# Graph attention in two shares: elementwise work of the second share moved to later tiles, a longer last block, last group summed in halves

## What was changed

On VectorE the inverse of group g (0 to 4) goes from behind tile 4g+3 to behind tile 4g+9 and the finish from behind 4g+5 to behind 4g+11. On ScalarE the elu parts go from behind tile 4g+4 to behind 4g+9, and the norm of group g from behind 4g+10 to behind 4g+14 (that of group 4 behind all tiles). The last block has 7 tiles instead of 5. The last group is summed as two halves of 256 columns in two banks, and projected, inverted and finished in halves, with VectorE making the positive parts of the second half. The norms of a late group stand ahead of the next group's copy of sums. The flag's matmul goes into the first share and its copy to the start of the second.

```diff
--- before.py
+++ after.py
@@ -46,9 +46,10 @@
 PARTS = ((0, 3), (3, NB))
 NC = len(PARTS)
 DEEP = 9
-LATE = 5
+LATE = 7
+AHEAD = 9
 BANK_OF = (4, 0, 1, 2, 3, 5, 6, 7)
-FLAG_PAIR = PAIRS - 3
+FLAG_TILE = 20
 EARLY = 6
 PLAIN = 5
 WARM = 6
@@ -235,6 +236,7 @@
             "acc_done", "projected", "linv_ready", "exp_ready", "elu_ready", "y_ready"))
         chain, var_ready, var_step, rstd_ready, shift_ready, out_act, out_dve, out_done = (sem(n) for n in (
             "chain", "var_ready", "var_step", "rstd_ready", "shift_ready", "out_act", "out_dve", "out_done"))
+        end_positive = sem("end_positive")
         late_parts, late_var, late_root, late_rstd, late_shift, normed_act, normed_dve = (
             sem(n) for n in ("late_parts", "late_var", "late_root", "late_rstd", "late_shift", "normed_act", "normed_dve"))
 
@@ -280,12 +282,19 @@
         def acc_of(g):
             return banks[:, BANK_OF[g], :]
 
+        def last_acc(h):
+
+            return banks[:, (BANK_OF[GROUPS - 1], BANK_OF[0])[h], 0:2 * P]
+
+        flag_ps = banks[0:1, BANK_OF[NB], 0:1]
+        ends = banks[:, 0:4:3, 0:D + 1]
+
         def spread_at(g):
             return banks[:, (4, 6, 7, 4, 6)[g], :] if g < NB else acc_of(g)
 
         def slot(g):
 
-            return 2 if g == GROUPS - 1 else g % 2
+            return g % 2
 
         def slots(g):
             return banks[:, 2 * slot(g):2 * slot(g) + 2, :].rearrange("p a (b c) -> p (a b) c", b=2)
@@ -539,6 +548,20 @@
                     last = nc.scalar.activation(positive(g)[:, n, :], slots(g)[:, n, 0:D], ACT.Relu,
                                                 scale=linv[:, GROUP * g + n:GROUP * g + n + 1])
                 last.then_inc(late_parts, 1)
+
+            def last_sums(h):
+                act.wait_ge(acc_done, GROUPS + h)
+                nc.scalar.copy(sums_of(GROUPS - 1)[:, 2 * P * h:2 * P * (h + 1)],
+                               last_acc(h)).then_inc(sums_act, 1)
+
+            def last_exp():
+
+                act.wait_ge(linv_ready, GROUPS + 1)
+                t = TILES - 2
+                nc.scalar.activation(y[:, t, :], ends[:, 0, 0:D], ACT.Exp, scale=linv[:, t:t + 1]).then_inc(late_parts, 1)
+                act.wait_ge(end_positive, 1)
+                nc.scalar.activation(y[:, t + 1, :], ends[:, 1, 0:D], ACT.Exp, scale=linv[:, t + 1:t + 2]
+                                     ).then_inc(late_parts, 1)
 
             def late_norm(g, h):
                 act.wait_ge(late_shift, 2 * (g - NB) + h + 1)
@@ -630,23 +653,25 @@
             sums_off(0)
             for j in range(2, TILES):
                 second_share(j)
-                if j % 4 == 0 and j // 4 <= NB:
-                    elu_parts(j // 4 - 1)
-                if j % 4 == 2 and 2 <= j // 4 <= NB + 1:
-                    norm(j // 4 - 2)
+                if j % 4 == AHEAD % 4 and j >= AHEAD and (j - AHEAD) // 4 < NB:
+                    elu_parts((j - AHEAD) // 4)
+                if j % 4 == (AHEAD + 5) % 4 and j >= AHEAD + 5 and (j - AHEAD - 5) // 4 < NB - 1:
+                    norm((j - AHEAD - 5) // 4)
+            norm(NB - 1)
             sums_off(NB)
             late_elu_parts(NB, 0)
             late_elu_parts(NB, 1)
+            late_norm(NB, 0)
+            late_norm(NB, 1)
             sums_off(NB + 1)
-            late_norm(NB, 0)
             late_elu_parts(NB + 1, 0)
-            late_norm(NB, 1)
             late_elu_parts(NB + 1, 1)
-            sums_off(GROUPS - 1)
+            last_sums(0)
             late_norm(NB + 1, 0)
+            late_norm(NB + 1, 1)
             late_elu_parts(GROUPS - 1, 0)
-            late_norm(NB + 1, 1)
-            late_elu_parts(GROUPS - 1, 1)
+            last_sums(1)
+            last_exp()
             late_norm(GROUPS - 1, 0)
             late_norm(GROUPS - 1, 1)
 
@@ -858,6 +883,37 @@
                     last = nc.vector.bn_stats(stats[:, t, :], y[:, t, :])
                 chained(last)
                 for t in two:
+                    last = nc.vector.bn_aggr(mv[:, t, :], stats[:, t, :])
+                last.then_inc(late_var, 1)
+
+            def last_invert(h):
+                g = GROUPS - 1
+                dve.wait_ge(projected, GROUPS + h)
+                total = slots(g)[:, 0:2, D] if h == 0 else ends[:, :, D]
+                chained(nc.vector.tensor_scalar(linv[:, pair(g, h)], total, TINY, None, ALU.max))
+                nc.vector.reciprocal(linv[:, pair(g, h)], linv[:, pair(g, h)]).then_inc(linv_ready, 1)
+
+            def last_positive():
+                g, t = GROUPS - 1, TILES - 2
+                dve.wait_ge(linv_ready, GROUPS + 1)
+                nc.vector.tensor_scalar(positive(g)[:, 3, :], ends[:, 1, 0:D], linv[:, t + 1:t + 2], 0.0, ALU.mult, ALU.max
+                                        ).then_inc(end_positive, 1)
+                dve.wait_ge(late_parts, 2 * (GROUPS - NB))
+                nc.vector.tensor_scalar(positive(g)[:, 2, :], ends[:, 0, 0:D], linv[:, t:t + 1], 0.0, ALU.mult, ALU.max
+                                        ).then_inc(end_positive, 1)
+                dve.wait_ge(end_positive, 2)
+                chained(nc.vector.tensor_tensor(positive(g)[:, 2:4, :], positive(g)[:, 2:4, :], x_sb[:, pair(g, 1), :],
+                                                ALU.add))
+
+            def last_finish():
+                yh = y[:, pair(GROUPS - 1, 1), :]
+                dve.wait_ge(late_parts, 2 * (GROUPS - NB) + 1)
+                chained(nc.vector.scalar_tensor_tensor(out=yh, in0=yh, scalar=1.0, in1=positive(GROUPS - 1)[:, 2:4, :],
+                                                       op0=ALU.min, op1=ALU.add))
+                for t in (TILES - 2, TILES - 1):
+                    last = nc.vector.bn_stats(stats[:, t, :], y[:, t, :])
+                chained(last)
+                for t in (TILES - 2, TILES - 1):
                     last = nc.vector.bn_aggr(mv[:, t, :], stats[:, t, :])
                 last.then_inc(late_var, 1)
 
@@ -939,31 +995,32 @@
                     find_bad()
             with dve.Fori(PLAIN, PAIRS) as q:
                 first_share(q)
+            dve.wait_ge(bad_summed, 1)
+            nc.vector.tensor_copy(flag[0:1, :], flag_ps).then_inc(flag_ready, 1)
             second_share(0)
             second_share(1)
             sums_off()
             for j in range(2, TILES):
                 second_share(j)
-                if j % 4 == 3 and j // 4 < NB:
-                    invert(j // 4)
-                if j % 4 == 1 and 1 <= j // 4 <= NB:
-                    finish(j // 4 - 1)
-                if j == 2 * FLAG_PAIR + 2:
-                    dve.wait_ge(bad_summed, 1)
-                    nc.vector.tensor_copy(flag[0:1, :], acc_of(0)[0:1, 0:1]).then_inc(flag_ready, 1)
+                if j % 4 == AHEAD % 4 and j >= AHEAD and (j - AHEAD) // 4 < NB:
+                    invert((j - AHEAD) // 4)
+                if j % 4 == (AHEAD + 2) % 4 and j >= AHEAD + 2 and (j - AHEAD - 2) // 4 < NB:
+                    finish((j - AHEAD - 2) // 4)
             invert(NB)
             late_finish(NB, 0)
             late_finish(NB, 1)
             late_norm(NB, 0)
+            late_norm(NB, 1)
             invert(NB + 1)
-            late_norm(NB, 1)
             late_finish(NB + 1, 0)
             late_finish(NB + 1, 1)
             late_norm(NB + 1, 0)
-            invert(GROUPS - 1)
+            last_invert(0)
             late_norm(NB + 1, 1)
             late_finish(GROUPS - 1, 0)
-            late_finish(GROUPS - 1, 1)
+            last_invert(1)
+            last_positive()
+            last_finish()
             late_norm(GROUPS - 1, 0)
             late_norm(GROUPS - 1, 1)
 
@@ -1068,7 +1125,22 @@
                 for c in range(NC):
                     weighted(j, u, c, last)
 
+            def late_half(j, h):
+
+                g = GROUPS - 1
+                first = (g - NB) * BANK + 2 * P * h
+                if j == 0 and h == 1:
+                    pe.wait_ge(sums_act, 1)
+                last = nc.tensor.matmul(last_acc(h), feats(j),
+                                        late_ring(j)[:, first:first + 2 * P], start=j == 0, stop=j == TILES - 1)
+                if j == TILES - 1:
+                    last.then_inc(acc_done, 1)
+                return last
+
             def late_weighted(j, g):
+                if g == GROUPS - 1:
+                    late_half(j, 0)
+                    return late_half(j, 1)
                 ins = nc.tensor.matmul(acc_of(g), feats(j), late_ring(j)[:, (g - NB) * BANK:(g - NB + 1) * BANK],
                                        start=j == 0, stop=j == TILES - 1)
                 if j == TILES - 1:
@@ -1091,14 +1163,20 @@
                     pe.wait_ge(sums_act, 4)
                 if g > NB:
                     pe.wait_ge(sums_act, 4 + g - NB)
-                if slot(g) == 2:
-                    pe.wait_ge(flag_ready, 1)
-                elif g - 2 >= NB:
```

(34 more changed lines are left out.)

## What the kernel has to compute

```python
def gat(x, adj, W, a):
    h = x @ W
    e = (h @ a[:D, 0])[:, None] + (h @ a[D:, 0])[None, :]
    e = jnp.where(e > 0, e, 0.01 * e)
    attention = jax.nn.softmax(jnp.where(adj > 0, e, -1e12), axis=1)
    return jax.nn.elu(attention @ h)

x = _layernorm(x + first_attention(x, adj, ...))
x = _layernorm(x + gat(x, adj, W, a))
```

## The kernel as it stood

| | |
|---|---|
| time, median of 3 runs | 446.83 us (446.4 to 447.8) |
| the profiled execution: its own time, its span | 448.4 us, 446.5 us |
| TensorE busy | 416.6 us (93%) |
| VectorE busy | 337.8 us (76%) |
| ScalarE busy | 340.7 us (76%) |
| mean granted TensorE clock | 0.981 |
| TensorE idle before L1072 (second share's matmuls), waiting for VectorE's masks | 3.0 us |
| VectorE idle before L811 into deep_ring (its masks), waiting for ScalarE's excesses | 14.7 us |
| ScalarE idle before L554 (elu parts), waiting for VectorE's inverse | 10.2 us |

### One profiled run, no edit

The page is one execution under the profiler, slowest core; times in us unless marked ns, Lnnn a source line. Parts: engine busy times, 40 slices in busy tenths (PEclk is TensorE's granted clock), DMA queues, the critical chain, the costliest instruction groups (busy, mean ns, idle before and its releaser), DMA issues.

```text
span 446.5 us, 5522 instructions
## 1 busy us (share of the span) xinstructions
PE 416.6 (93%) x1817; PEld 257.2 (58%) x1817; DVE 337.8 (76%) x610; ACT 340.7 (76%) x428; POOL 74.8 (17%) x93
## 2 busy tenths in 40 slices
PE   7847999999999999989989999999999999998991
PEld 5735887888878787864444444444444444443340
DVE  1775789898898989867866676676767777779756
ACT  2564688888988898889597878778787878888654
POOL 1450002020220202032300000000000044445013
PEclk9988899999999999999999999999999999999997
DMA  8987999999999989800000000000000000000001
GB/s 269 410 327 260 341 397 408 408 410 407 409 408 409 381 311 377 298 2 0 0 0 1 1 0 0 0 1 0 0 0 1 0 12 13 25 23 23 23 21 54
DMA packets 26940, 71.82 MB, mean 161 GB/s; under 512 B 2328, under 2 KB 11806, under 8 KB 26910
## 3 DMA queue, kind: packets, MB, share of 16 engines
q1 hardware_dynamic: 26896, 71.44, 42.2%
q10 hardware_dynamic: 14, 0.00, 0.0%
HBM read 69.34 MB, written 2.10 MB: 160 GB/s over the span
## 4 chain that ended last, share of the span: by engine, by line
PE 67%; DVE 20%; ACT 8%; issue 2%; DMA 1%; POOL 1%; SPq 0%; POOLq 0%; DVEq 0%
PE banks L1059 26%; PE banks L1017 26%; DVE deep_ring L811 6%; PE banks L1004 6%; PE banks L1072 5%; DVE mask L672 4%; ACT deep_ring L503 2%; DVE ring L811 2%; PE banks L1032 1%; ACT y L554 1%; ACT ring L557 1%; DVE stats L844 1%; DMA x_sb<-in_x 1%; PE banks L991 1%; ACT store L456 1%
## 5 line engine op out<-in xcount | busy, mean ns | idle before, releaser
L1017 PE MATMUL banks<-ring,feat 128*128 128x512 f32 x512 | 129.3, 405 | 1.5 <-ACT ring L465 1.5
L1059 PE MATMUL banks<-ring,feats_all 128*128 128x512 f32 x300 | 129.3, 592 | 1.2 <-DVE ring L811 1.2
L811 DVE SCALAR_TENSOR_TENSOR ring<-ring,store 128x1536 f32<-128x1536 f32 x65 | 94.2, 1491 | 39.2 <-ACT ring L503 39.2
L503 ACT ACTIVATE ring<-grow_a,minus,fac 128x1536 f32<-128x1536 f32 x64 | 92.8, 1453 | 23.7 <-PE banks L1059 22.2
L1017 PEld LDWEIGHTS banks<-ring,feat 128*128 128x128 f32 x512 | 96.3, 194 | 21.3 <-ACT ring L465 1.7
L1059 PEld LDWEIGHTS banks<-ring,feats_all 128*128 128x128 f32 x300 | 56.8, 190 | 72.8 <-issue 64.8
L1072 PE MATMUL banks<-deep_ring,feats_all 128*128 128x512 f32 x180 | 79.9, 596 | 3.0 <-DVE deep_ring L811 3.0
L456 ACT COPY store<-banks 128x2048 uint16<-128x2048 uint16 x31 | 57.8, 1864 | 26.5 <-PE banks L1004 26.5
L465 ACT CAST ring<-store 128x1024 fp32r<-128x1024 uint8 x62 | 63.2, 1048 | 4.0 <-PE banks L1017 1.9
L811 DVE SCALAR_TENSOR_TENSOR deep_ring<-deep_ring,store 128x1536 f32<-128x1536 f32 x30 | 51.4, 1745 | 14.7 <-ACT deep_ring L503 14.7
L736 DVE CAST ring<-store 128x1024 fp32r<-128x1024 uint8 x66 | 45.0, 687 | 20.6 <-ACT store L456 16.4
(11 more groups left out here) (148 smaller groups left out, 304.6 us busy)
## 6 DMA issues: line engine op xcount, KB each, us to landing
store<-in_adj SPq DMA_DIRECT2D x78, 512.0 KB, 7.7
adj_sb<-in_adj SPq DMA_DIRECT2D x50, 512.0 KB, 8.1
x_sb<-in_x SPq DMA_DIRECT2D x4, 512.0 KB, 6.0
out_x<-y SPq DMA_DIRECT2D x5, 256.0 KB, 2.1
out_x<-y SPq DMA_DIRECT2D x6, 128.0 KB, 1.7
store<-in_L_gnn_W_fc SPq DMA_DIRECT2D x1, 64.0 KB, 1.8
store<-in_L_gnn_W SPq DMA_DIRECT2D x1, 64.0 KB, 2.1
store<-in_L_gnn_b_fc ACTq DMA_DIRECT2D x2, 0.5 KB
```

The lines of the kernel that those rows point to most:

```text
L503: nc.scalar.activation(to, source, ACT.Relu, bias=minus1[:, :], scale=fac[:, j:j + 1]).then_inc(excess_ready, 1)
L811: nc.vector.scalar_tensor_tensor(out=r, in0=r, scalar=1.0, in1=m, op0=ALU.add, op1=ALU.mult).then_inc(weights_ready, 1)
L1017: last = nc.tensor.matmul(acc[:, g % 2, :], feat[:, 2 * q + b, part, :], ring1[:, n, b * GROUP * P:(b + 1) * GROUP * P], start=(q == 0 and ...
L1059: ins = nc.tensor.matmul(acc_of(g), feats(j), ring[u][c][:, at_:at_ + BANK], start=j == 0, stop=last)
```

## A guess before measuring

VectorE and ScalarE pace TensorE through a handshake in the second share. Plus 10 us to the last mask, plus 3.4 for matmuls, plus 2.5 for order, minus 3 for the tail: plus 13 us, 459.5 us, range 452 to 466.

## Measured

Change in run time: +3.7%.

The changed kernel takes 462.9 us (median of six runs) against 446.6 us in the same comparison. Five of its runs lie between 461.9 and 464.4 us; the sixth took 617.9 us at a mean granted clock of 0.657, the slow state, and the ratio, 1.0368 with a 95% interval of 1.0331 to 1.0404, goes by the other five. It is 16.3 us slower.

A forecast was written before the change was run, and what follows sets the result against it.

The forecast's parts named there:

- The main cause: Second share: inverse moves six tiles, elu parts five, so both follow one tile; VectorE idles 3.77 us instead of 2.14.
- The period and the last mask: Second share: VectorE's period goes from about 11.8 to 14.9 us (13.4 first group); last mask ends near 434 us.
- plus 10 us: Second share: last mask ends near 434 us instead of near 424; the flag wait of 1.6 us lies within.
- The strongest objection: Second share: VectorE's free lead over tiles 2 to 9 (9 us) carries all five groups, giving 442 us; faster 0.05.
- Four more matmuls, 3.4 us: Behind the last mask: TensorE has 14 instead of 10 matmuls of 0.86 us, plus 3.4 us.
- The order, 2.5 us: Behind the last mask: ScalarE normalizes group 5 before copying group 6's sums, so projections wait, plus 2.5 us.
- The tail, minus 3 us: End of the kernel: summing the last group in halves shortens what follows, minus 3 us.

## Looking back

### Why the prediction was right, and where its terms missed

**The main cause, as forecast.** In the second share (the second pass over the 32 tiles) ScalarE makes an excess for each tile and VectorE turns it into a mask; in between they finish the groups summed before, and there they work in step: ScalarE's elu parts wait for VectorE's inverse, and VectorE's next mask waits for the excess that ScalarE makes behind the elu parts. Before, the elu parts stood one tile behind the inverse, so VectorE had one excess in hand and was idle for 2.14 us in each group. The change moved the inverse by six tiles and the elu parts by only five. Both now follow the same tile, as the prediction said; VectorE has nothing in hand, and it is idle for 3.80 us; the norm, now right behind the next excess, costs it another 1.31 us. The distance between two inverses grew from 11.80 to 14.87 us. These two waits, the long one in all five groups and the short one in all but the first, are the main cause of the slowdown. With the elu parts one tile later (and the norms back at two tiles behind the next elu parts) and all the rest of the change kept, the distance was 11.80 us again and the kernel took 448.95 us instead of 462.9. With the elu parts one tile earlier in the kernel before, the norms right behind the next excess, and nothing else of the change, it took 460.6 us against 446.8. With only the norms one tile later in the changed kernel, the short wait was gone and the long one stayed: 13.47 us between inverses, and 456.3 us in a single run. The Trainium skill, page "PSUM — Partial Sum Buffer", section "Engine vs sequencer instructions", says that the queues of ScalarE and VectorE are strict FIFO; the trace agrees: ScalarE stood idle for 5.08 us before the elu parts while excesses for which it needed no inverse came behind them in its program.

**The period and the last mask.** The prediction said that VectorE's period becomes 14.9 us, 13.4 for the first group: measured 14.87 and 13.47. It put the last mask at 434 us, 10 us later than before; measured from the start of the second share, it was 9.9 us later (92.1 against 82.2 us), and VectorE's busy time in those stretches was 64.8 and 64.7 us. All of the difference is waiting. With elu parts and norms moved back into their old distances the same stretch took 78.2 us, 4 us less than before. The rest of the change thus gains 4 us here (the wait of 1.6 us for the flag is gone, and no run separates the other parts), and the two waits cost 14 us, not 10: 8.3 us from the distance between inverse and elu parts, 5.6 us from the place of the norm. The prediction's plus 10 us, which counted the flag's wait in, was the net of the two.

**The strongest objection.** The prediction named as the way to a faster kernel that the lead of VectorE over its first tiles, made before the first inverse, carries all five groups, so that TensorE never waits. The lead was there: TensorE waited for no mask until 396 us. But a loss of 3 us in each group used it up, and then TensorE waited 13.0 us in eight places, where it had waited 3.0 us.

**The terms behind the last mask missed.** The prediction summed plus 3.4 us for four more matmuls, plus 2.5 us for the order of norms and copies, and minus 3 us for the shorter tail: plus 2.9 us. It gave no working for the 2.5 and the 3. Measured from the last mask to the last norm: plus 5.5 us, 25.7 instead of 20.2.

- *Four more matmuls, 3.4 us: not additive.* In the changed kernel the end is paced by ScalarE, which copies the sums of a group before TensorE can project them. With a block of five tiles instead of seven in the changed kernel, the four copies stood the same distances apart (8.33, 4.23, 5.10 us), the stretch from the last mask to the last norm was 25.7 us as well, and TensorE only waited longer (2.88 instead of 1.17 us before the projection of group 6).
- *The order, 2.5 us: about right.* The norms of group 5 ahead of the copy of group 6 put 8.33 us between the two copies instead of 5.27. Alone, in the kernel before, this order cost 3.1 us from the last mask to the last norm and a ratio of 1.0107 (1.0061 to 1.0154). Undone on top of the later elu parts, in a kernel with the block of seven, it gave back only 1.4 us, because then TensorE's seven tiles pace that copy, 6.96 us behind the first. The two costs hide each other.
- *The tail, minus 3 us: wrong in sign.* From the last copy to the last norm it did become shorter, 6.4 instead of 8.5 us. But the prediction counted only that. The last group now passes ScalarE and VectorE as two pieces, and from the copy of group 6 to the last copy it took 9.35 us instead of 5.27: plus 4.1 us to gain 2.1. The first piece's copy stands behind the elu parts of group 6 (4.25 us behind that group's copy). The second piece's copy, 5.10 us behind the first's, stands behind both norms of group 6 (3.7 us, of which 2.8 us are waits for VectorE) and behind the first piece's elu parts (1.0 us). So the 4.1 us belong to the halves and to the place of those two norms together; no run took either of them out alone, and their shares stay open.
- A further 0.4 us: the norm of group 4, moved behind all tiles, ends after the last mask and delays the first copy.

The forecast of the main cause was no luck: mechanism, period and last mask came as said. That the total of 459.5 us came as near to 462.9 as it did is in part luck, since behind the last mask a cost that did not arise (3.4 us) stood against a gain that was none (3 us).

### What to carry to other kernels

When two in-order engines feed each other, what counts is not how early or late a step is but how many tiles lie between the step that releases and the step that waits: move both by the same number, and look for the longest chain that runs across both engines between two instructions of the pacing one. A step put into an engine that is idle a third of the time can still cost most of its length (here 1.4 us of a norm's 1.67), if the idle time lies elsewhere in the cycle. Split a last group only after asking who paces the end: if it is the engines behind the matmuls, every piece is one more passage through their chain, and what else stands in their order ahead of the piece counts too.

### What the runs showed of the hardware

The granted clock of TensorE fell in the changed kernel while it waited for masks, and came back. Windows of the trace (stretch, its length, busy time of each engine with instructions, granted clock, share of DMA, GB/s):

```profile
410.00:420.00 10.00, 4.76 (x15) 2.43 (x14) 5.85 (x10) 5.80 (x14) 4.50 (x4) 1.00 0.00 0
420.00:430.00 10.00, 6.19 (x8) 1.61 (x7) 8.87 (x14) 7.22 (x5) 4.41 (x3) 0.52 0.08 26
430.00:435.00 5.00, 4.35 (x13) 1.75 (x12) 2.08 (x2) 2.12 (x5) 2.06 (x2) 0.93 0.05 17
```

After a stretch in which it was busy for 4.76 of 10 us, the clock stood at 0.52 of full, which is the level of 1.2 GHz. Six matmul instructions took 4.58 us there, where six at full clock took 2.74 us in the kernel before; part of the 4.58 us is the spacing of the masks, which came 1.68 us apart, two instructions for each. It cost next to nothing: with the elu parts one tile later the clock stayed at 1.00 up to the last mask, and still the first copy of sums began 1.64 us behind the last mask there, against 1.65 us here. The two levels are those that the Trainium skill gives, page "TensorE: Matmul & The Clock Gate", Part 1; the rows agree with them.

The last store took 2.3 us or 3.4 us from the end of the last norm to the end of the span, 3.4 us in the changed kernel and in the one with later elu parts, 2.2 to 2.4 us in the six others; with the block of five tiles the last instructions are the same as in the changed kernel, and it took 2.2 us. So about 1 us of a difference between two single spans can come from there. The Trainium skill, page "DMA: Bandwidth & Descriptors", section "Anatomy of one DMA — SWDGE (gpsimd) path", puts most of a fixed cost of about 2 us, for a transfer issued from GpSimd, on the receipt of the write. These stores were issued from SyncE, and no run here splits their time.
